# Attention over 2708 nodes on one core: steps of one key tile with all queries, and a step of their own for the last 20 keys

## The chip, the core and the metric

One Trainium2 chip; the kernel runs on one of its cores. TensorE (PE) multiplies matrices into PSUM, ScalarE (ACT) computes functions such as the exponential, VectorE (DVE) and GpSimd (POOL) do elementwise work, SyncE (SP) issues most DMAs. The metric is the device time of one execution in microseconds.

## What is computed

Two layers on a graph of 2708 nodes with 128 features, each followed by a residual sum and a normalisation. The first is a graph convolution applied twice. The second, which takes nearly all of the time, is an attention whose logits get the adjacency matrix added twice:

```python
q = (x @ Wq.T).reshape(d, n, h)          # d = 128 groups ("heads"), n = 2708, h = 8
k = (x @ Wk.T).reshape(d, n, h)
v = (x @ Wv.T).reshape(d, n, h)
a = jnp.einsum('dnh,dmh->dnm', q, k) * scale
a = a + spatial_encoding + edge_encoding  # both are adj
a = jax.nn.softmax(a, axis=2)
out = jnp.einsum('dnm,dmh->dnh', a, v)
```

So there are 128 heads of width 8, each with a full 2708 x 2708 matrix of exponentials.

## The kernel before

`layer0` (lines 80 to 381) loads the transposed adjacency into SBUF as bf16, in tiles of 128 keys, and computes the first layer; `project` writes queries, keys (each value split in bf16 parts, 48 rows and two rows of a guard that stands for the maximum) and values to DRAM; `weigh` (601) turns a third of the adjacency columns into weights exp(2 adj); `attend` (627) is the loop over the heads; `check_sums` looks at the sums of exponentials, `true_guards` and a second `attend` have a body only if a flag says so (here they are skipped), and `finish` (1019) divides, projects and normalises. Each of these is a block in which every engine runs its own instruction list; the order comes from semaphores alone.

In `attend` the keys of a head are 22 tiles of 128 (the last has 20 real rows, `REST`), the queries two halves of 1356 (`HALF`), a half being three chunks of 452 (`CH`) or four quarters of 339 (`QT`). A **step** takes a pair of key tiles with one half of the queries, so a head has 2 x 11 = 22 steps (`STEPS`). On each engine a step is:

- TensorE: six score matmuls (line 852), in pairs on the row bands 0 and 64, one for each key tile, into six PSUM banks; then eight sums (869) of the step before the last, four side by side in column groups, into one bank for each half. Third pairs of scores wait for the small exponential of the step before, the first two for VectorE's additions of the step before.
- VectorE: two additions (802) of twice the adjacency to chunks 0 and 1, from PSUM into the tile `prob`.
- ACT: the small exponential (824) of chunk 2, straight from PSUM, then the large one (827) of chunks 0 and 1 in place.
- GpSimd: the product (770) of chunk 2 with the weights exp(2 adj).

`prob` has three buffers. When a half's sums are complete, in the second step of the next half, VectorE copies them to SBUF (793) and SP stores them; the sums have one bank for each half, so the copy of one half runs while the other accumulates. Heads are written out six at a time (`LOOPED`) in a loop of 21 passes, with the last two heads behind it. SP loads keys for a head while the one before runs, and each half of the queries into both bands.

Of the kernel before, what the change touches and what calls it, by code (L numbers as in the profile page):

```python
# [33 lines left out]
N = 2708  # L34
D = 128
# [11 lines left out]
STEPS = 2 * PAIRS  # L47
# [9 lines left out]
QK_HALF = 3 * PAIRS  # L57
LOOPED = 6
PASSES = HEADS // LOOPED
LEN = LOOPED * STEPS  # L60


def chunk(keep, half, t, c):

    if c < 2:
        return keep["adj_a"][:, half, t // 2, t % 2, c * CH:(c + 1) * CH]
    return keep["adj_b"][:, half, t // 2, t % 2]
# [12 lines left out]
def layer0(nc, dram, keep):  # L80
# [4 lines left out]
    ident = keep["ident"]  # L85
    with ExitStack() as ctx:
# [5 lines left out]

        xs = sb("xs", [128, T, D])
        part = [sb(f"part{k}", [128, T, D], BF16) for k in range(3)]
# [40 lines left out]
        y_out = sem("y_out")  # L135
        block = ctx.enter_context(nc.Block())
# [28 lines left out]
        @block.gpsimd  # L165
        def _(pool):
            for t in range(T):
                r = rows(t)
                if t == FULL:
                    pool.wait_ge(pads, 4)  # L170
                for half in range(2):
                    n0, n1 = half * HALF, min(N, (half + 1) * HALF)
                    n2 = n0 + 2 * CH
                    at = slice(128 * t, 128 * t + r)
                    pool.dma_start(adj_a[0:r, half, t // 2, t % 2], adjT[at, n0:n2]).then_inc(adj_in[t], 16)
                    pool.dma_start(adj_b[0:r, half, t // 2, t % 2, 0:n1 - n2], adjT[at, n2:n1]).then_inc(adj_in[t], 16)
            nc.gpsimd.memset(ident[:], 0.0).then_inc(id_made, 1)
            pool.wait_ge(id_made, 1)
            nc.gpsimd.affine_select(out=ident[:], in_=ident[:], compare_op=ALU.not_equal, fill=1.0, base=0,
                                    pattern=[[-1, 128]], channel_multiplier=1).then_inc(id_made, 1)  # L180

        @block.tensor
        def _(pe):
            def aggregate(rnd, t0, n):
                for t in range(t0, t0 + n):
                    if rnd == 0:
                        pe.wait_ge(adj_in[t], 64)
# [130 lines left out]
        def _(dve):  # L318
# [40 lines left out]
            nc.vector.memset(adj_a[:, :, PAIRS - 1, 1], 0.0).then_inc(pads, 1)  # L359
            nc.vector.memset(adj_b[:, :, PAIRS - 1, 1], 0.0).then_inc(pads, 1)  # L360
            dve.wait_ge(pads, 3)
            nc.vector.memset(adj_b[:, 1, :, :, CH - (NP - N):CH], 0.0).then_inc(pads, 1)
# [238 lines left out]
def weigh(nc, keep):  # L601


    adj_b = keep["adj_b"].rearrange("p h a j n -> p (h a) (j n)")
    weight = keep["weight"][:].rearrange("p h a n -> p (h a) n")
    n = 2 * PAIRS
# [20 lines left out]
def attend(nc, dram, keep, tag, flag=None):  # L627
# [3 lines left out]

    adj_a, weight = keep["adj_a"], keep["weight"]
    with ExitStack() as ctx:
# [8 lines left out]
        k_st = sb("k_st", [128, 2, T * 128], BF16)  # L645
        v_aug = sb("v_aug", [128, 2, T, H + 1])
        o_sb = sb("o_sb", [128, QT])
# [12 lines left out]

        weighed = sem("weighed")
        o_copied = sem("o_copied")
        stores = sem("stores")

        o_out = [sem(f"o_out{j}") for j in range(2)]

        QK0 = 2 * QK_HALF + 1
        PV0 = 2 * T - 4 + 1
# [13 lines left out]
        def halves_multiplied(eng, n):  # L682

            eng.wait_ge(qk, n * QK_HALF + 1)

        def halves_summed(eng, n):

            eng.wait_ge(pv, n * T + 1)
# [6 lines left out]
        def _(sp):  # L695
            with when(sp, flag):
                def load_k(at, par):
                    for band in (0, 64):
                        for r0, n in ((0, 24), (24, 16), (40, 8)):
                            sp.dma_start(k_st[band + r0:band + r0 + n, par, 0:N], kd[0:n, bass.ds(at, N)]).then_inc(k_in[par], 16)  # L700

                def load_q(at, half):
                    w = min(HALF, N - half * HALF)
                    cols = bass.ds(at, w)
                    for band in (0, 64):
                        for j in range(3):
                            sp.dma_start(q_st[band + 8 * j:band + 8 * j + 8, half, 0:w], qd[0:8, cols]).then_inc(q_in[half], 16)
                        for j in range(2):
                            sp.dma_start(q_st[band + 24 + 8 * j:band + 32 + 8 * j, half, 0:w], qd[8:16, cols])\
                              .then_inc(q_in[half], 16)  # L710
                        sp.dma_start(q_st[band + 40:band + ROWS, half, 0:w], qd[16:26, cols]).then_inc(q_in[half], 16)

                def load_v(at, par):
                    sp.dma_start(v_aug[:, par, 0:FULL, 0:H],
                                 vflat[bass.ds(at, FULL * 128 * H)].rearrange("(t p h) -> p t h", p=128, h=H)).then_inc(v_in[par], 16)
                    sp.dma_start(v_aug[0:REST, par, FULL, 0:H],
                                 vflat[bass.ds(at + FULL * 128 * H, REST * H)].rearrange("(p h) -> p h", h=H)).then_inc(v_in[par], 16)

                def store(at, half):

                    for j in range(4):
                        w = min(QT, N - half * HALF - j * QT)
                        sp.dma_start(dram["od"][0:H + 1, bass.ds(at[j], w)],
                                     o_sb[32 * j:32 * j + H + 1, 0:w]).then_inc(o_out[half], 16)

                sp.wait_ge(ready, 2)
                sp.wait_ge(filled, 2)
                def heads(i, n):
                    for k in range(n):
                        par = k % 2  # L730
                        at = i * (LOOPED * N) + k * N
                        done = i * (2 * LOOPED) + 2 * k
                        halves_multiplied(sp, done)
                        load_k(at, par)
                        halves_summed(sp, done)
                        load_v(at * H, par)
                        halves_multiplied(sp, done + 1)
                        load_q(at, 0)
                        sp.wait_ge(o_copied, done + 1)
                        sp.sem_inc(stores, 1)  # L740
                        store([at + j * QT for j in range(4)], 0)
                        halves_multiplied(sp, done + 2)
                        load_q(at + HALF, 1)
                        sp.wait_ge(o_copied, done + 2)
                        sp.sem_inc(stores, 1)
                        store([at + (HALF + j * QT) for j in range(4)], 1)

                passes(sp, heads)
                sp.wait_ge(o_copied, 2 * HEADS + 1)
                store([HEADS * N + j * QT for j in range(4)], 0)  # L750
                sp.wait_ge(o_copied, 2 * HEADS + 2)
                store([HEADS * N + HALF + j * QT for j in range(4)], 1)
                for half in range(2):
                    sp.wait_ge(o_out[half], 64 * (HEADS + 1))

        @block.gpsimd
        def _(pool):
            with when(pool, flag):
                nc.gpsimd.memset(k_st[:], 1.0).then_inc(filled, 1)
                pool.wait_ge(filled, 1)  # L760
                nc.gpsimd.memset(k_st[:, :, N:], 0.0).then_inc(filled, 1)
# [3 lines left out]
                def heads(i, n):  # L765
                    for s in range(n * STEPS):
                        half, pair = s % STEPS // PAIRS, s % PAIRS
                        p = prob[:, buffer(s), :, 2 * CH:]
                        pool.wait_ge(exps, i * (2 * LEN) + EXPS0 + 2 * s + 1)
                        nc.gpsimd.tensor_tensor(p, p, weight[:, half, pair].rearrange("p (j n) -> p j n", n=CH),  # L770
                                                ALU.mult).then_inc(weighed, 1)
# [4 lines left out]
        def _(dve):  # L776
            with when(dve, flag):
# [3 lines left out]
                nc.vector.memset(q_st[:], 0.0)  # L781
                nc.vector.memset(v_aug[:], 0.0).then_inc(ready, 1)
                dve.wait_ge(ready, 1)
                nc.vector.memset(v_aug[0:REST, :, FULL, H:H + 1], 1.0)
                nc.vector.memset(v_aug[:, :, 0:FULL, H:H + 1], 1.0).then_inc(ready, 1)
# [4 lines left out]
                def copy_sums(n_full, n_out, half):  # L790
                    halves_summed(dve, n_full)
# [443 lines left out]
```

## Time and profile before

| | us |
|---|---|
| median of the runs (lowest, highest) | 7411.58 (7410.56, 7416.06) |
| profiled execution | 7409.28 |
| its span, first to last instruction | 7407.4 |
| ACT busy in it | 6982.0 |
| PE busy | 6379.0 |
| VectorE busy | 6313.0 |
| GpSimd busy | 6128.7 |
| steps of the loop | 2816 |

Busy is the union of the records of an engine; on ACT and TensorE one record can begin while the one before still runs, so the sum of the means is more than the busy time. An idle time stands with the instruction that ended it and with what that instruction waited for. The loop over the heads fills the stretch from about 483 to 7286 us.

### The profile page before, as it was taken

The numbers are of one execution on the slowest core, as the hardware profiler recorded it, in microseconds if no ns is written. First come the engines' busy times: TensorE is split into PE (matmuls) and PEld (weight loads), VectorE is DVE, ScalarE is ACT, GpSimd is POOL, SyncE is SP. The second block draws the span as 40 slices with busy tenths as digits, with TensorE's granted clock in tenths as the row PEclk, the third lists the DMA queues.
The fourth block names the chain that finished last, engine by engine and source line by source line (L and its number), as shares of the span: only waits on it lengthen the run. The fifth ranks groups of instructions, "written<-read, shape, count | busy, mean of one in ns | idle before, by whom it ended". The sixth has DMA issues, their size and how long they took to land. (4 is left out here: it accounts for less than half of the span.)

```text
span 7407.4 us, 182261 instructions
## 1 busy us (share of the span) xinstructions
PE 6379.0 (86%) x63676; PEld 2003.2 (27%) x63676; DVE 6313.0 (85%) x6287; ACT 6982.0 (94%) x5852; POOL 6128.7 (83%) x2958
## 2 busy tenths in 40 slices
PE   9658888888888888888888888888888888888886
PEld 4322222222222222222222222222222222222224
DVE  1768888888888888888888888888888888888886
ACT  1469999999999999999999999999999999999994
POOL 2348888888888888888888888888888888888883
PEclk9889999999999999999999999999999999999998
DMA  4531111111111111111111111111111111111113
GB/s 88 171 110 24 27 24 27 24 27 24 27 24 26 24 26 24 25 25 24 27 23 27 23 27 24 27 24 27 23 27 23 27 23 27 23 27 24 27 24 96
DMA packets 561489, 253.69 MB, mean 34 GB/s; under 512 B 404212, under 2 KB 518416, under 8 KB 560452
## 3 DMA queue, kind: packets, MB, share of 16 engines
q1 hardware_dynamic: 548292, 227.07, 16.1%
q0 software_dynamic: 12288, 14.67, 1.1%
q8 instruction: 550, 9.01, 0.5%
q14 instruction: 359, 2.94, 0.1%
HBM read 195.10 MB, written 61.10 MB: 35 GB/s over the span
## 5 line engine op out<-in xcount | busy, mean ns | idle before, releaser
L770 POOL TENSOR_TENSOR prob<-prob,weight 128x904 f32<-128x904 f32 x2816 | 5981.9, 2124 | 835.8 <-ACT prob L824 835.8
L802 DVE SCALAR_TENSOR_TENSOR prob<-adj_a,scores 128x904 f32<-128x904 bf16 x5632 | 5918.1, 1092 | 762.6 <-PE scores L852 751.0
L827 ACT ACTIVATE prob<-prob 128x1808 f32<-128x1808 f32 x2816 | 5913.4, 2100 | 3.3 <-DVE prob L802 3.3
L869 PE MATMUL sums<-prob,v_aug 128*9 128x339 f32 x45088 | 3743.3, 449 | 3.8 <-POOL prob L770 1.7
L824 ACT ACTIVATE prob<-scores 128x904 f32<-128x904 f32 x2816 | 3689.2, 1310 | 24.7 <-PE scores L852 24.7
L852 PE MATMUL scores<-q_st,k_st 50*128 50x452 bf16 x16896 | 2634.4, 359 | 817.2 <-ACT prob L824 785.0
L852 PEld LDWEIGHTS scores<-q_st,k_st 50*128 50x128 bf16 x16896 | 809.1, 92 | 3486.9 <-ACT prob L824 1646.4
L869 PEld LDWEIGHTS sums<-prob,v_aug 128*9 128x9 f32 x45088 | 962.3, 89 | 1555.6 <-issue 1552.6
L572 POOL TENSOR_TENSOR parts<-weight,parts 128x1024 bf16<-128x1024 f32 (+1 forms) x44 | 93.7, 2129 | 271.3 <-DVE parts L552 264.4
L190 PE MATMUL ps<-adj_a,part 128*128 128x452 bf16 x528 | 145.6, 357 | 13.9 <-DMA weight<-in_adjT_dram 11.5
L793 DVE COPY o_sb<-sums 128x339 f32<-128x339 f32 x257 | 131.2, 510 | 25.1 <-PE sums L869 4.4
L519 ACT ACTIVATE parts<-ps 128x1024 bf16<-128x1024 f32 (+1 forms) x44 | 45.5, 1034 | 69.7 <-DMA k_d<-parts 52.1
L544 DVE SCALAR_TENSOR_TENSOR weight<-ps,parts 128x1024 f32<-128x1024 f32 (+1 forms) x44 | 53.7, 1220 | 54.1 <-ACT weight L522 45.2
L1118 ACT COPY zT<-ps 128x1024 f32<-128x1024 f32 (+1 forms) x22 | 21.5, 979 | 81.6 <-PE ps L1090 81.6
L190 PE MATMUL ps<-weight,part 128*128 128x452 bf16 x264 | 93.8, 355 | 0.0
L488 PE MATMUL ps<-wk,yT 128*128 128x512 f32 (+1 forms) x88 | 56.1, 774 | 43.7 <-DVE weight L544 34.9
L527 ACT COPY weight<-ps 128x1024 f32<-128x1024 f32 (+1 forms) x22 | 22.5, 1021 | 51.1 <-DMA v_d<-weight 48.0
L190 PEld LDWEIGHTS ps<-adj_a,part 128*128 128x128 bf16 x528 | 50.6, 97 | 64.9 <-issue 16.2
L297 ACT COPY yT<-ps 128x452 f32<-128x452 f32 x3 | 1.4, 544 | 67.8 <-PE ps L190 67.8
L488 PE MATMUL ps<-wv,yT 128*128 128x512 f32 (+1 forms) x88 | 47.3, 664 | 15.4 <-ACT weight L527 15.4
L371 DVE COPY yT<-ps 128x452 f32<-128x452 f32 (+1 forms) x3 | 1.7, 621 | 67.2 <-PE ps L190 67.2
L1090 PE MATMUL ps<-ident,z 128*128 128x128 f32 (+1 forms) x176 | 24.6, 288 | 38.3 <-DVE z L1138 38.3
(93 smaller groups left out, 736.6 us busy)
## 6 DMA issues: line engine op xcount, KB each, us to landing
k_st<-k_d SPq DMA_DIRECT2D x256, 126.9 KB
q_st<-q_d SPq DMA_DIRECT2D x1280, 21.2 KB
q_st<-q_d SPq DMA_DIRECT2D x1280, 21.1 KB
k_st<-k_d SPq DMA_DIRECT2D x256, 84.6 KB
k_d<-parts SPq DMA_DIRECT2D x10, 1536.0 KB
q_d<-parts SPq DMA_DIRECT2D x10, 1536.0 KB
o_d<-o_sb SPq DMA_DIRECT2D x903, 11.9 KB
z<-o_d SPq DMA_DIRECT2D x21, 576.0 KB, 5.5
```

Source lines behind the costliest of these rows:

```text
L190: last = nc.tensor.matmul(ps[:, c, 0:CH], part[k][:, t, :], chunk(keep, c // 3, t, c % 3), start=(t == 0 and k == 0), stop=(t == T - 1 and ...
L488: last = nc.tensor.matmul(ps[0:rows(t), bank + j, :], lhs, w[c][:, 512 * j:512 * (j + 1)], start=True, stop=True)
L519: nc.scalar.activation(buffer(i)[:, 0:8], by_row(bank(i)), ACT.Copy, scale=sc).then_inc(high, 1)
L544: nc.vector.scalar_tensor_tensor(out=by_row(rem[0:r, i % 2]), in0=by_row(bank(i)), scalar=sc, in1=buffer(i)[:, 0:8], op0=ALU.mult, op1=ALU ...
L572: nc.gpsimd.tensor_tensor(buffer(i)[:, 16:24], by_row(rem[0:rows(t), i % 2]), buffer(i)[:, 8:16], ALU.subtract).then_inc(low, 1)
L770: nc.gpsimd.tensor_tensor(p, p, weight[:, half, pair].rearrange("p (j n) -> p j n", n=CH), ALU.mult).then_inc(weighed, 1)
L793: nc.vector.tensor_copy(o_sb[:], O[:, half, 0:QT]).then_inc(o_copied, 1)
L802: nc.vector.scalar_tensor_tensor(out=prob[:, buffer(s), :, cols], in0=adj_a[:, half, pair, :, cols], scalar=ADJ_GAIN, in1=S[:, 2 * u:2 * u ...
L824: nc.scalar.activation(prob[:, buffer(s), :, 2 * CH:], S[:, 4:6, 0:CH], ACT.Exp).then_inc(exps, 1)
L827: nc.scalar.activation(p, p, ACT.Exp).then_inc(exps, 1)
L852: last = nc.tensor.matmul(S[:, 2 * u + j, 0:CH], k_st[band, par, 128 * t:128 * (t + 1)], q_st[band, half, cols], start=True, stop=True)
L869: last = nc.tensor.matmul(O[32 * g:32 * g + H + 1, half, 0:QT], v_aug[:, par, t, :], prob[:, buffer(s), j, g * QT:(g + 1) * QT], start=(t ...
```

## The change

A step now takes one key tile with all queries: the two row bands hold the two halves of the queries in place of two key tiles. A head has 21 such steps, over the 21 full tiles. The 20 keys left over are a small step of their own, in step 8 of each head: the queries stand in four groups of 339 for each half, and the scores of group g with the 20 keys go to the partitions 32g to 32g + 19. The keys are stored four times for that, each copy at other columns of a block that is zero elsewhere, and eight matmuls add up in two banks; two more add twice the adjacency, multiplied by a matrix with 2 on its diagonal. ACT takes the exponential of both banks in one instruction of 678 elements, and two steps later eight more matmuls add its products with the values to the sums. Queries and sums are now held for a head, not for a half: one copy of both banks in each head's second step, and the queries are double buffered by head.

Besides: the adjacency's layout in SBUF, the padded tile in `layer0` and the loads of the 20 rows change with it; identity matrices are built where they are used (on GpSimd, in `true_guards` outside the conditional body); the buffer for the sums in DRAM begins with two unused heads instead of one. The core of the diff:

```diff
-LEN = LOOPED * STEPS
+LEN = LOOPED * FULL
+LEFT = FULL * 128
+LEFT_AT = 8
...
-    n = 2 * PAIRS
+    n = FULL
...
                     for band in (0, 64):
                         for r0, n in ((0, 24), (24, 16), (40, 8)):
-                            sp.dma_start(k_st[band + r0:band + r0 + n, par, 0:N], kd[0:n, bass.ds(at, N)]).then_inc(k_in[par], 16)
...
+                            sp.dma_start(k_st[band + r0:band + r0 + n, par, 0:LEFT], kd[0:n, bass.ds(at, LEFT)])\
+                              .then_inc(k_in[par], 16)
+                            sp.dma_start(k_left[band + r0:band + r0 + n, par, :, 0:REST],
+                                         kd[0:n, bass.ds(at + LEFT, REST)].rearrange("r (a c) -> r a c", a=1)
+                                         .broadcast_to((n, 4, REST))).then_inc(k_in[par], 16)
...
+                def copy_sums(i, k):
+
+                    summed_before(dve, i, k)
+                    dve.wait_ge(o_out, i * (128 * LOOPED) + 128 * (k + 1))
+                    nc.vector.tensor_copy(o_sb[:], O[:, :, 0:QT]).then_inc(o_copied, 1)
...
                         nc.scalar.activation(prob[:, buffer(s), :, 2 * CH:], S[:, 4:6, 0:CH], ACT.Exp).then_inc(exps, 1)
+                        if s % FULL == LEFT_AT:
+                            k = s // FULL
+                            act.wait_ge(left_qk, i * LOOPED + k + 1)
+                            act.wait_ge(left_pv, i * LOOPED + k + 1)
+                            nc.scalar.activation(prob_left[:], S[:, 0:2, 0:QT], ACT.Exp).then_inc(left_exp, 1)
...
+                    if t == LEFT_AT + 1 and u == 0:
+                        pe.wait_ge(left_exp, i * LOOPED + k + 1)
...
-                    for j in range(2):
-                        t, band = 2 * pair + j, slice(64 * j, 64 * j + ROWS)
-                        last = nc.tensor.matmul(S[:, 2 * u + j, 0:CH], k_st[band, par, 128 * t:128 * (t + 1)],
-                                                q_st[band, half, cols], start=True, stop=True)
+                    for half in range(2):
+                        band = slice(64 * half, 64 * half + ROWS)
+                        last = nc.tensor.matmul(S[:, 2 * u + half, 0:CH], k_st[band, par, 128 * t:128 * (t + 1)],
+                                                q_st[band, par, cols], start=True, stop=True)
...
+                        if t == 0:
+                            pe.wait_ge(o_copied, i * LOOPED + k + 2)
...
+                def left_scores(i, k, s):
+
+                    par = k % 2
+                    pe.wait_ge(added, i * (2 * LEN) + 2 * s + 3)
+                    for g in range(4):
+                        for half in range(2):
+                            band = slice(64 * half, 64 * half + ROWS)
+                            nc.tensor.matmul(S[:, half, 0:QT], k_st[band, par, LEFT + 128 * g:LEFT + 128 * (g + 1)],
+                                             q_st[band, par, g * QT:(g + 1) * QT], start=(g == 0), stop=False)
+                    for half in range(2):
+                        last = nc.tensor.matmul(S[:, half, 0:QT], twice[:], keep["left"][:, half], start=False, stop=True)
+                    last.then_inc(left_qk, 1)
+
+                def left_sums(i, k):
+                    par = k % 2
+                    pe.wait_ge(left_exp, i * LOOPED + k + 1)
+                    for half in range(2):
+                        for g in range(4):
+                            last = nc.tensor.matmul(O[32 * g:32 * g + H + 1, half, 0:QT], v_left[:, par, g, :],
+                                                    prob_left[:, half, :], start=False, stop=False)
+                    last.then_inc(left_pv, 1)
...
-                    for s in range(n * STEPS):
-                        scores(i, s, 0)
-                        scores(i, s, 1)
-                        scores(i, s, 2)
+                    for s in range(n * FULL):
+                        for u in range(3):
+                            scores(i, s, u)
                         sums(i, s - 2, 0)
+                        if s % FULL == LEFT_AT:
+                            left_scores(i, s // FULL, s)
                         sums(i, s - 2, 1)
+                        if s % FULL == LEFT_AT + 2:
+                            left_sums(i, s // FULL)
```

## Rows read from the trace of the kernel before

**Rows 1.** The page: busy time (share) xinstructions, and the granted clock by slice.
```profile
PE 6379.0 (86%) x63676; PEld 2003.2 (27%) x63676; DVE 6313.0 (85%) x6287; ACT 6982.0 (94%) x5852; POOL 6128.7 (83%) x2958
...
PEclk9889999999999999999999999999999999999998
```

**Rows 2.** Costliest groups, 600 to 7150 us: xcount | busy us, mean ns | idle before.
```profile
L770 POOL TENSOR_TENSOR prob<-prob,weight 128x904 f32<-128x904 f32 x2716 | 5769.4, 2124 | 783.3 <-ACT prob L824 783.3
L827 ACT ACTIVATE prob<-prob 128x1808 f32<-128x1808 f32 x2715 | 5724.8, 2109 | 0.0
L802 DVE SCALAR_TENSOR_TENSOR prob<-adj_a,scores 128x904 f32<-128x904 bf16 x5430 | 5706.0, 1092 | 718.7 <-PE scores L852 707.2
L869 PE MATMUL sums<-prob,v_aug 128*9 128x339 f32 x43440 | 3605.4, 449 | 2.1
L824 ACT ACTIVATE prob<-scores 128x904 f32<-128x904 f32 x2716 | 3582.2, 1319 | 0.0
L852 PE MATMUL scores<-q_st,k_st 50*128 50x452 bf16 x16290 | 2538.7, 359 | 775.8 <-ACT prob L824 759.9
```

**Rows 3.** Timeline, two steps from 3000 us: start us, us, engine, line, out<-in xcount.
```profile
3000.69 2.07 ACT L827 ACTIVATE prob<-prob 128x1808 f32<-128x1808 f32 x1
...
3002.29 1.28 ACT L824 ACTIVATE prob<-scores 128x904 f32<-128x904 f32 x1
...
3003.09 2.08 ACT L827 ACTIVATE prob<-prob 128x1808 f32<-128x1808 f32 x1
3003.18 2.10 DVE L802 SCALAR_TENSOR_TENSOR prob<-adj_a,scores 128x904 f32<-128x904 bf16 x2 [0.31 <-PE scores L852]
...
3003.63 0.36 PE L852 MATMUL scores<-q_st,k_st 50*128 50x452 bf16 x2 [0.30 <-ACT prob L824]
...
3003.92 1.33 PE L869 MATMUL sums<-prob,v_aug 128*9 128x339 f32 x16
...
3005.18 0.56 PE L852 MATMUL scores<-q_st,k_st 50*128 50x452 bf16 x4
```

**Rows 4.** Timeline, the loop's second step, where ACT still waits.
```profile
486.94 0.75 PE L852 MATMUL scores<-q_st,k_st 50*128 50x452 bf16 x6
487.35 2.10 DVE L802 SCALAR_TENSOR_TENSOR prob<-adj_a,scores 128x904 f32<-128x904 bf16 x2 [1.33 <-PE scores L852]
...
489.48 1.71 ACT L827 ACTIVATE prob<-prob 128x1808 f32<-128x1808 f32 x1 [0.83 <-DVE prob L802]
```

**Rows 5.** Timeline, a step with a copy of the sums.
```profile
3035.95 1.40 ACT L824 ACTIVATE prob<-scores 128x904 f32<-128x904 f32 x1
...
3036.79 0.51 DVE L793 COPY o_sb<-sums 128x339 f32<-128x339 f32 x1
3037.22 4.26 DVE L802 SCALAR_TENSOR_TENSOR prob<-adj_a,scores 128x904 f32<-128x904 bf16 x4
...
3038.35 1.41 ACT L824 ACTIVATE prob<-scores 128x904 f32<-128x904 f32 x1
...
3039.34 2.02 ACT L827 ACTIVATE prob<-prob 128x1808 f32<-128x1808 f32 x1
```

**Rows 6.** Timeline, the last stage: accumulating matmuls of one tile.
```profile
7330.22 1.95 PE L1100 MATMUL ps<-wo,zT 128*128 128x128 f32 x16
```

**Rows 7.** Timeline, from the last copy's stores to the last stage's first load.
```profile
7286.73 1.35 SPq L723 DMA_DIRECT2D o_d<-o_sb  x4
...
7303.46 0.15 DVE L922 CAST flag<-worst 128x1 int32<-128x1 f32 x1 [0.55 <-POOL worst L928]
7313.54 1.98 SPq L1063 DMA_DIRECT2D z<-o_d  x2
```

**Rows 8.** Timeline, the weights and the preparation ahead of the loop.
```profile
443.44 16.96 ACT L619 ACTIVATE weight<-weight 128x9944 f32<-128x9944 bf16 x5
...
461.83 4.79 POOL L759 MEMSET k_st<- 128x5632 bf16 x1 [34.85 <-POOLq L607]
...
471.08 0.09 DVE L785 MEMSET v_aug<- 128x42 f32 x1
```

More of the change, by code:

```diff
@@ L46 @@
 PAIRS = T // 2
-STEPS = 2 * PAIRS
+OFF = 2 * N
 NB = -(-N // 128)
@@ L91, in sem @@
             return ctx.enter_context(nc.semaphore(name))
+        ident = sb("ident", [128, 128])
         xs = sb("xs", [128, T, D])
+        last_tile = sb("last_tile", [128, NP], BF16)
+        keep["last"] = last_tile
+        left = keep["left"]
         part = [sb(f"part{k}", [128, T, D], BF16) for k in range(3)]
@@ L166, in _ @@
         def _(pool):
[L167 to L170, printed above, removed]
+            for t in range(FULL):
+                at = slice(128 * t, 128 * t + 128)
                 for half in range(2):
@@ L661, in attend @@
         weighed = sem("weighed")
+        id_made = sem("id_made")
         o_copied = sem("o_copied")
         stores = sem("stores")
-        o_out = [sem(f"o_out{j}") for j in range(2)]
-        QK0 = 2 * QK_HALF + 1
-        PV0 = 2 * T - 4 + 1
+        o_out = sem("o_out")
+        left_qk = sem("left_qk")
+        left_exp = sem("left_exp")
+        left_pv = sem("left_pv")
+        QK0 = 3 * FULL + 1
+        PV0 = 2 * FULL - 4 + 1
         EXPS0 = 3
@@ new lines, in left_sums @@
+                def left_sums(i, k):
+                    par = k % 2
+                    pe.wait_ge(left_exp, i * LOOPED + k + 1)
+                    for half in range(2):
+                        for g in range(4):
+                            last = nc.tensor.matmul(O[32 * g:32 * g + H + 1, half, 0:QT], v_left[:, par, g, :],
+                                                    prob_left[:, half, :], start=False, stop=False)
+                    last.then_inc(left_pv, 1)
+                for half in range(2):
+                    for g in range(4):
+                        nc.tensor.matmul(O[32 * g:32 * g + H + 1, half, 0:QT], v_aug[:, 1, 0, :], prob[:, 1, 0, 0:QT],
+                                         start=True, stop=False)
@@ L885, in _ @@
                 passes(pe, heads)
                 for s in (-2, -1):
-                    for j in range(2):
-                        sums(PASSES, (HEADS - PASSES * LOOPED) * STEPS + s, j)
+                    for half in range(2):
+                        sums(PASSES, (HEADS - PASSES * LOOPED) * FULL + s, half)
 def check_sums(nc, dram, flag):
@@ L1051, in finish @@
         out_done = sem("out_done")
+        id_made = sem("id_made_f")
         chain = sem("chain_f")
@@ L1102, in out @@
                 last.then_inc(out_mm, 1)
+            pe.wait_ge(id_made, 2)
             pe.wait_ge(w_in, 16)
@@ L1109, in _ @@
             out(T - 1)
+        @block.gpsimd
+        def _(pool):
+            nc.gpsimd.memset(ident[:], 0.0).then_inc(id_made, 1)
+            pool.wait_ge(id_made, 1)
+            nc.gpsimd.affine_select(out=ident[:], in_=ident[:], compare_op=ALU.not_equal, fill=1.0, base=0,
+                                    pattern=[[-1, 128]], channel_multiplier=1).then_inc(id_made, 1)
         @block.scalar
```

219 lines of the change are left out of this document (112 added, 107 removed).

## The prediction

> **What bounds the kernel now.** I read first the busy line and the slices of the page [rows 1], then the costliest groups of the steady stretch [rows 2], then two steps in order of time [rows 3]. The page has ScalarE (ACT) busy for 94% of the span, ahead of TensorE (86%), VectorE (85%) and GpSimd (83%). In the steady stretch [rows 2] the reader should look at the idle column: the two exponentials have 0.0 us of idle time in 6550 us, while VectorE waited 707 us for scores and TensorE 760 us for ACT. So ACT alone sets the step, and its records overlap (2.11 + 1.32 us in a step that is shorter). The step itself comes from ends, since a start is recorded while the exponential before still runs: the ends of the records in [rows 3] are 3002.76, 3003.57 and 3005.17, so the small exponential (904 elements a partition) costs 0.81 us, the large one (1808) 1.60 us, a step 2.41 us, and a head 22 steps, 53.0 us. 2816 such steps are 6790 of the 7407 us; the clock of TensorE is at its higher level, 2.4 GHz, nearly all through [rows 1].
>
> The other engines run on one loop with a known slack. Call the end of a step's small exponential 0. In [rows 3] (0 is 3003.57) the third pair of scores starts at +0.06, the sums of an older step at +0.35, the first two pairs of scores of the step after next at +1.61, and VectorE's two additions, which began at 3003.18 and took 2.10, begin for that later step at +2.02, one step of 2.41 on, and end at +4.12. The large exponential that needs them ends at +6.42. Unhindered it takes 1.71 us from 0.03 us after the additions [rows 4], so they could end 6.42 - 4.12 - 1.74 = 0.56 us later. That is the slack. [rows 5] supports it in part: there a copy pushed the additions back until the large exponential was recorded as starting just when they ended (3039.34), and yet it ended at 3041.36, 1.60 us after the small one at 3039.76, as always.
>
> **What goes.** A head has 21 steps in place of 22: 2.41 us of ACT less. A step keeps its shapes on every engine (6 score matmuls of 452 columns, 8 sums of 339, two additions, two exponentials, one product), and only which tile and which half a matmul takes is changed, so I leave its cost.
>
> **What comes, walked through.** Now 0 is the end of the small exponential of step 8. The sums of step 6 began at 0.35 - 2.41 = -2.06. Four sums run side by side and a step's 16 matmul records span 1.33 us, of which the last alone is 0.45 [rows 2, 3]: four waves of about 0.29 us, 1.14 together, and 0.11 us more until scores follow (1.26 from 3003.92 to 3005.18). The first half of the sums is therefore through at -1.49, and the group of the 20 keys can start at -1.38; VectorE is done with the two banks that it overwrites at -1.7. Its eight score matmuls run in pairs on two row bands, as before. Six score matmuls took 0.75 us and a pair alone 0.36 [rows 3, 4], so pairs of 452 columns follow one another in 0.195 us and I take 0.15 for 339. Four pairs, one change to all 128 rows at 0.11, two mask matmuls at 0.15: the last starts at -0.52, ends near -0.22. ACT is then still on its own small exponential, so nothing waits. The extra exponential of 678 elements costs by the two lengths of [rows 3] (0.79 us for 904 elements more) 0.81 - 226 x 0.00087 = 0.61 us. All later ACT work moves by **0.61**; the large exponential ends at 2.21.
>
> The Trainium skill, page "ScalarE: Activation LUTs", section "What ACT_TABLE_LOAD costs", has 186 ns + 0.833 ns per element with 93 ns of overlap, which would make this 0.66 us and the sum 6 us worse; no row has this shape.
>
> Next, TensorE. The second half of the sums ends at 0.31, scores could follow at 0.42, but the first scores of step 9 overwrite what the extra exponential reads: they wait until 0.61 + 0.06 = 0.67, where they stood at -0.80 before. Queued behind that wait on TensorE is everything of step 9. Scores end 0.36 later, the additions go from 1.08 to 3.18, and the large exponential of step 9 can end at 3.18 + 1.74 = 4.92; ACT alone would have it at 2.21 + 2.41 = 4.62. Stall **0.30**. Then: sums of step 7 from 1.37, first scores of step 10 at 2.63, its additions from 3.09 (VectorE is busy until then) to 5.19, no stall, large exponential at 7.33; third scores of step 10 at 3.44, sums of step 8 from 3.74 to 4.88. Here the eight extra sums stand, four waves, 1.14 us, to 6.02, and the scores of step 11 come at 6.13. Additions from 6.54 to 8.64, large exponential at 10.38 and not at 7.33 + 2.41 = 9.74. Stall **0.64**. In step 12 the additions end at 10.65, ready for 12.39 where ACT comes to 12.79: the loop has its slack back.
>
> Head boundary: both halves of the sums are now copied at once, and the next head's first sums wait for that copy. The copy of 339 elements occupies VectorE for 0.43 us [rows 5]; an addition of 904 takes 1.03, so 339 more elements are 0.37 us and the copy 0.79. In [rows 5] it starts 0.56 us ahead of the small exponential's end (3037.35), so the additions then go from 0.23 to 2.32, ready for 4.06 where ACT comes to 4.01: stall **0.05**, bounds 0 and 0.2. The sums wait at most until 0.36, where they start anyway. The other copy of each head is gone, and was hidden already.
>
> GpSimd's product (2.12 of each 2.41 us, [rows 2]) follows the small exponential and keeps the same margin. DMAs: a head's queries fall from 24 issues to 12, its keys rise from 6 to 12, values from 2 to 5, stores stay 8; all are issued a whole head ahead and I cost them at nothing, the cover being some 50 us of steps; without it each of the issues would stand on the path at about 0.3 us [rows 7].
>
> Sum for a head: -2.41 + 0.61 + 0.30 + 0.64 + 0.05 = -0.81 us, times 128 = **-104 us**. Once only: one row fewer in the weights, 16.96 us for most of 21 [rows 8], -0.8; at the end a copy longer by 0.37 and four more stores after it at 0.34 each [rows 7], +1.7; GpSimd's longer preparation ahead of the loop, today 4.79 us and done at 467 where VectorE ends its own at 471.2 [rows 8], and four more issues of about 0.3 ahead of the first scores, 0 (0 to +4); the identity that the guard block now builds on GpSimd even when its body is skipped, in the 10 us between flag and last stage [rows 7], +0.7 (0 to +2). Together about +2. The profiled execution took 7409.3 us (span 7407.4): 7307. The median of the runs lies 2.3 us above it: **7310 us**.
>
> **The rivals.** The modes of the array. Scores to sums cost 0.09 us more than a pair's pitch and sums to scores 0.11 [rows 3]; the changes from two bands to all rows and from there to the sums have no row. If each empties the array for 0.36, a whole recorded score pair, the extra exponential ends at 0.79, scores of step 9 start at 0.91, stalls become 0.36 and 0.64: 0.24 us a head worse, 7341. This is the rule of the Trainium skill, "TensorEngine Tiling (Array Packing)", section "Tiling Modes": a change of mode drains the engine. It speaks against this change, and the 0.09 and 0.11 show it cheap where this kernel has it already.
>
> The slack. If ACT does need the additions at its recorded start, as in [rows 5] (2.06 us ahead of its end, not 1.74), the stalls inside a head grow by 0.32 together (the second is counted from an ACT that is already later) and the one at the boundary by 0.32: 0.17 us a head are left, 7391. Against it: the same record is 1.71 us long when nothing runs ahead of it [rows 4], so the longer one is queueing.
>
> The extra sums cost nothing. If TensorE has caught up before them, the 0.64 falls away: 7228. TensorE idles only some 0.3 us a step [rows 3] and needs 1.14, so I doubt it.
>
> Slower: the group of 20 keys runs one matmul after another's end, since all pairs add into the same two banks. At 0.36 us, the recorded length, in place of 0.15, its last result comes at 0.78, the extra exponential ends at 1.54 instead of 0.61, and with the later stalls a head gains 0.12 us: 7428. From a pitch of about 0.35 us this decides. Against it: 16 accumulating matmuls into one bank took 1.95 us [rows 6], 0.12 each, and the sums' waves follow at streaming speed. For it: no row has two bands adding up in two banks.
>
> That the change does not cut the steps can't be: the loops run over 21 in place of 22.
>
> **How the numbers follow.** Forecast 0.55 (7310, some 25 us either way: the extra exponential can cost no more than the small one's 0.81, 26 us, pairs of matmuls between 0.15 and 0.20, the copy's stall between 0 and 0.2); modes 0.14 (7341); slack 0.12 (7391); extra sums free 0.07 (7228); serial group 0.12 (7428). The range from 7255 to 7395 takes in the first three and leaves the last two out, 0.19. A measurement of this kernel tells about 0.2%, 15 us, from no change: below 7397 lie the forecast, modes, free sums and most of the slack case, 0.83; within, the rest of it and the near end of the serial case, 0.06; above 7426, 0.11.
>
> **What would show it.** In the profile after: ACT's large exponentials 2688 in number and 128 new ones of 678 elements; in steps 8, 9 and 11 of a head ends of the large exponential 3.02, 2.71 and 3.05 us apart, all others 2.41; VectorE's waits for scores long in steps 9 and 11; a copy near 0.87 us. A matmul pitch over 0.3 us in the group of 20 keys, or a wait of the extra exponential for scores, would show me wrong, as would stalls outside these three steps.

## The result and the profile after

The changed kernel takes 7374.34 us (median; 7373.36 to 7378.84) beside 7411.64 for the kernel before on the same chip: a ratio of 0.995, with 0.9936 to 0.9965 as its 95% interval. That is 37 us faster where 102 were forecast (7412 to 7310). The profiled execution took 7377.9 us, its span is 7376.1 (before: 7407.4).

The busy line and the clock of the page after, beside [rows 1]:

```profile
PE 6381.1 (87%) x64196; PEld 1990.8 (27%) x64196; DVE 6003.8 (81%) x5907; ACT 6794.1 (92%) x5724; POOL 5864.1 (80%) x2845
...
PEclk9879999999999999999999999999999999999998
```

ACT still leads. The clock's slices differ in one digit; what lies behind it stands below. The costliest groups of the steady stretch, 600 to 7150 us, with the same columns as [rows 2]:

```profile
L823 DVE SCALAR_TENSOR_TENSOR prob<-adj_a,scores 128x904 f32<-128x904 bf16 x5217 | 5451.1, 1092 | 986.7 <-PE scores L877 984.5
L849 ACT ACTIVATE prob<-prob 128x1808 f32<-128x1808 f32 x2608 | 4513.5, 1731 | 117.1 <-DVE prob L823 116.7
...
L841 ACT ACTIVATE prob<-scores 128x904 f32<-128x904 f32 x2609 | 2450.9, 939 | 22.7 <-PE scores L877 22.5
...
L814 DVE COPY o_sb<-sums 128x678 f32<-128x678 f32 x125 | 108.1, 865 | 16.3 <-PE sums L891 2.8
L846 ACT ACTIVATE prob_left<-scores 128x678 f32<-128x678 f32 x124 | 95.6, 771 | 0.0
```

The idle column of ACT, 0.0 in [rows 2], now has 117.1 us of waits for VectorE's additions and 22.7 for scores. In this stretch the forecast had about (0.30 + 0.64 + 0.05) x 124 = 123 us of stalls, so the first number looks like what was forecast. The waits have to be placed before they can be read so. First an ordinary head, steps 8 to 11 (columns as in [rows 3]):

```profile
3047.96 1.73 ACT L849 ACTIVATE prob<-prob 128x1808 f32<-128x1808 f32 x1
...
3049.14 0.76 PE L903 MATMUL scores<-q_st,k_st 50*128 50x339 bf16 x8
3049.57 0.94 ACT L841 ACTIVATE prob<-scores 128x904 f32<-128x904 f32 x1
...
3049.83 0.47 PE L906 MATMUL scores<-left,twice 128*128 128x339 bf16 x2
...
3050.22 0.76 PE L891 MATMUL sums<-prob,v_aug 128*9 128x339 f32 x8
3050.37 0.77 ACT L846 ACTIVATE prob_left<-scores 128x678 f32<-128x678 f32 x1
...
3050.99 1.76 ACT L849 ACTIVATE prob<-prob 128x1808 f32<-128x1808 f32 x1
...
3051.19 0.75 PE L877 MATMUL scores<-q_st,k_st 50*128 50x452 bf16 x6 [0.21 <-ACT prob_left L846]
3051.60 4.12 DVE L823 SCALAR_TENSOR_TENSOR prob<-adj_a,scores 128x904 f32<-128x904 bf16 x4 [1.80 <-PE scores L877]
...
3053.74 1.71 ACT L849 ACTIVATE prob<-prob 128x1808 f32<-128x1808 f32 x1 [0.18 <-DVE prob L823]
...
3055.39 1.32 PE L914 MATMUL sums<-prob_left,v_left 128*9 128x339 f32 x16
...
3056.16 1.70 ACT L849 ACTIVATE prob<-prob 128x1808 f32<-128x1808 f32 x1
...
3056.65 0.75 PE L877 MATMUL scores<-q_st,k_st 50*128 50x452 bf16 x6
3057.05 4.12 DVE L823 SCALAR_TENSOR_TENSOR prob<-adj_a,scores 128x904 f32<-128x904 bf16 x4 [1.34 <-PE scores L877]
...
3059.19 1.71 ACT L849 ACTIVATE prob<-prob 128x1808 f32<-128x1808 f32 x1 [0.52 <-DVE prob L823]
```

The large exponentials end at 3049.69, 3052.75, 3055.45, 3057.86 and 3060.90. Over all 128 heads the median distance of these ends is 3.04 us in step 8, 2.71 in step 9, 3.05 in step 11, 2.44 in step 2 and 2.41 or 2.42 in all others. The forecast had 3.02, 2.71, 3.05, 2.46 and 2.41. The median head is 52.252 us long, 0.827 shorter than before; forecast 0.81. So the walk through a head holds, and the missing 64 us lie outside it. Every sixth head, the one that begins a new pass, is longer: 55.30 us on average. Here is the place where one pass of the loop ends and the next begins:

```profile
3023.43 1.33 PE L891 MATMUL sums<-prob,v_aug 128*9 128x339 f32 x16
...
3025.33 1.76 ACT L849 ACTIVATE prob<-prob 128x1808 f32<-128x1808 f32 x1
...
3027.30 0.80 PE L877 MATMUL scores<-q_st,k_st 50*128 50x452 bf16 x6 [2.54 <-issue]
...
3027.70 2.10 DVE L823 SCALAR_TENSOR_TENSOR prob<-adj_a,scores 128x904 f32<-128x904 bf16 x2 [2.92 <-PE scores L877]
...
3028.02 2.45 PE L891 MATMUL sums<-prob,v_aug 128*9 128x339 f32 x16
3028.13 0.92 ACT L841 ACTIVATE prob<-scores 128x904 f32<-128x904 f32 x1 [1.04 <-PE scores L877]
...
3029.84 1.71 ACT L849 ACTIVATE prob<-prob 128x1808 f32<-128x1808 f32 x1 [0.78 <-DVE prob L823]
...
3033.14 1.71 ACT L849 ACTIVATE prob<-prob 128x1808 f32<-128x1808 f32 x1 [0.61 <-DVE prob L823]
```

TensorE begins the new pass 2.54 us late, and no semaphore held it: the releaser is "issue". The large exponentials end at 3027.09, 3031.55 and 3034.85 in place of 2.41 apart, 2.94 us lost. The view of waits of the same stretch (engine, line, waited for: us in total, times, longest) counts them:

```profile
PE scores L877 <- issue: 51.1, 20, 2.9
```

Twenty of them, one for each time the loop goes round; the kernel before has no such line. The trace also records the instruction behind it, TensorE's branch back to the loop's head: 0.35 us in the kernel before, 2.93 to 3.64 us in the changed one, 59.0 us more over twenty.

The long branch also costs clock. In the kernel before, TensorE's granted clock is 1.00 (2.4 GHz) without a break from 487 to 7290 us. In the changed one it falls to 0.50 (1.2 GHz) behind 15 of the 20 branches, here from 3027.9 to 3031.3, after TensorE has stood idle for 2.54 us; the 16 records of sums at 3028.02 take 2.45 us where the same took 1.33 at 3023.43. The heads that begin these 15 passes are 3.38 us longer than an ordinary one, the other five 2.07, with branches of nearly the same length (3.32 and 3.25 us on average). So the branches cost the loop 61 us in all; by this comparison, an estimate, some 20 of them come through the clock, and a part of each branch is hidden by the loop's slack.

The whole difference of the two spans, -31.3 us, divides as follows. From the first large exponential's end to the last, -44.5 (6751.8 for 6796.3); without the 59.0 of the branches it would be -103.5. Ahead of the loop, +10.6 (the first one ends at 498.4 for 487.8): +1.5 where the weights' load starts (this varies from 207.3 to 210.3 among the kernels run here), +9.3 between that load and the last copy ahead of the weights (243.3 for 233.9 us, in `project`, of which the change touches no line), -0.2 from there. Behind the loop +2.5.

So two questions are left: what makes the branch long, and what makes an unchanged stage slower.

### The profile page after: what moved, and what is told of

Its sections match the earlier page's. It is cut to its first block and busy times, and to the rows that moved or that the text cites. A ratio compares the mean times of both kernels' runs of the same rounds, so it can differ in the third digit from the quotient of the medians.

```text
span 7376.1 us, 180600 instructions
## 1 busy us (share of the span) xinstructions
PE 6381.1 (87%) x64196; PEld 1990.8 (27%) x64196; DVE 6003.8 (81%) x5907; ACT 6794.1 (92%) x5724; POOL 5864.1 (80%) x2845
## 3 DMA queue, kind: packets, MB, share of 16 engines
q14 instruction: 359, 2.94, 0.1%
## 5 line engine op out<-in xcount | busy, mean ns | idle before, releaser
L789 POOL TENSOR_TENSOR prob<-prob,weight 128x904 f32<-128x904 f32 x2688 | 5711.8, 2125 | 1059.8 <-ACT prob L841 1059.8
L823 DVE SCALAR_TENSOR_TENSOR prob<-adj_a,scores 128x904 f32<-128x904 bf16 x5376 | 5617.2, 1092 | 1032.8 <-PE scores L877 1028.0
L849 ACT ACTIVATE prob<-prob 128x1808 f32<-128x1808 f32 x2688 | 4652.4, 1731 | 124.4 <-DVE prob L823 124.0
L891 PE MATMUL sums<-prob,v_aug 128*9 128x339 f32 x43040 | 3613.5, 451 | 8.8 <-DVE o_sb L814 6.7
L877 PE MATMUL scores<-q_st,k_st 50*128 50x452 bf16 x16128 | 2458.3, 360 | 764.8 <-ACT prob L841 559.5
L841 ACT ACTIVATE prob<-scores 128x904 f32<-128x904 f32 x2688 | 2525.5, 940 | 47.0 <-PE scores L877 46.8
L583 POOL TENSOR_TENSOR parts<-weight,parts 128x1024 bf16<-128x1024 f32 (+1 forms) x44 | 93.7, 2130 | 244.8 <-DVE parts L563 237.8
L914 PE MATMUL sums<-prob_left,v_left 128*9 128x339 f32 x2048 | 169.8, 448 | 0.0
L814 DVE COPY o_sb<-sums 128x678 f32<-128x678 f32 x129 | 111.5, 865 | 21.0 <-PE sums L891 7.1
L530 ACT ACTIVATE parts<-ps 128x1024 bf16<-128x1024 f32 (+1 forms) x44 | 45.5, 1034 | 76.4 <-DMA k_d<-parts 59.1
L846 ACT ACTIVATE prob_left<-scores 128x678 f32<-128x678 f32 x128 | 98.7, 771 | 0.0
L903 PE MATMUL scores<-q_st,k_st 50*128 50x339 bf16 x1024 | 97.1, 308 | 0.0
```

The lines of the kernel that those rows point to most:

```text
L583: nc.gpsimd.tensor_tensor(buffer(i)[:, 16:24], by_row(rem[0:rows(t), i % 2]), buffer(i)[:, 8:16], ALU.subtract).then_inc(low, 1)
L789: nc.gpsimd.tensor_tensor(p, p, weight[:, s % FULL], ALU.mult).then_inc(weighed, 1)
L814: nc.vector.tensor_copy(o_sb[:], O[:, :, 0:QT]).then_inc(o_copied, 1)
L823: nc.vector.scalar_tensor_tensor(out=prob[:, buffer(s), :, cols], in0=adj_a[:, t, :, cols], scalar=ADJ_GAIN, in1=S[:, 2 * u:2 * u + 2, 0:C ...
L841: nc.scalar.activation(prob[:, buffer(s), :, 2 * CH:], S[:, 4:6, 0:CH], ACT.Exp).then_inc(exps, 1)
L846: nc.scalar.activation(prob_left[:], S[:, 0:2, 0:QT], ACT.Exp).then_inc(left_exp, 1)
```

## The experiments

**The place of the branch.** Theory A: the branch waits for its target's instructions to be read from DRAM, and whether they are there in time depends on where the loop lies in the blocks of 256 instructions in which they are read. Rival B: the twelve key loads, which SP now issues just there, are in the way. The first kernel changes nothing but the place of TensorE's loop head in its block:

```diff
-    return nc.Fori(0, PASSES, engines=[eng.engine], hint_back_edge=True)
+    slot = {eng.engine: 55} if eng.engine == mybir.EngineType.PE else None
+    return nc.Fori(0, PASSES, engines=[eng.engine], hint_back_edge=True, head_slot=slot)
```

> The changed kernel, with one thing moved: on TensorE the loop over the heads begins at another place of its instruction stream (a fixed slot, 55, of a block of 256 instructions), nothing else differs. Theory A (the lost gain is TensorE waiting for instructions at the loop's branch back, because of where that branch falls in the stream): the 20 branches of about 3.3 us each fall to the 0.35 us of the kernel before, the first steps of every sixth head lose their stalls, some 59 us go, to about 7315 us; the three slow steps of every head (3.04, 2.71 and 3.05 us) stay. Theory B (the new loads of the small key copies, issued at the same time, hold up the instruction fetch): branches stay at about 3.3 us and the time at 7374 to 7378.

Measured: 7327.50 us, ratio 0.9884 (0.9868 to 0.9901). The same place in its trace:

```profile
3004.53 1.33 PE L892 MATMUL sums<-prob,v_aug 128*9 128x339 f32 x16
...
3005.79 0.56 PE L878 MATMUL scores<-q_st,k_st 50*128 50x452 bf16 x4
...
3006.20 2.10 DVE L824 SCALAR_TENSOR_TENSOR prob<-adj_a,scores 128x904 f32<-128x904 bf16 x2 [0.31 <-PE scores L878]
```

The scores of the new pass follow the sums at once, the branches take 0.35 us, the granted clock stays at 1.00 through all passes, and the loop is 6694.2 us long, 102.1 less than before. Median head (52.25) and its three long steps are unchanged. The gain over the changed kernel is 47 us (50.3 by the spans), not 59: 57.6 in the loop, while the weights' load began 1.5 later, `project` again took 243.5 and the end is 5.3 longer.

The second kernel leaves out the six small key loads (and counts six fewer where TensorE waits for keys):

```diff
-                            sp.dma_start(k_left[band + r0:band + r0 + n, par, :, 0:REST],
-                                         kd[0:n, bass.ds(at + LEFT, REST)].rearrange("r (a c) -> r a c", a=1)
-                                         .broadcast_to((n, 4, REST))).then_inc(k_in[par], 16)
```

> The changed kernel without the six loads a head of the small key copies (the scores of the last 20 keys are computed from what the tile was filled with); TensorE's instructions are the same in number and place. Theory A: the branches back stay at 3.3 us and the time within 3 us of the changed kernel. Theory B: they fall to 0.35 us and some 59 us go.

Measured: 7373.22 us in a single run, and in its waits the same line as above:

```profile
PE scores L874 <- issue: 49.7, 20, 2.8
```

B falls: the branches stay at 3.02 to 3.57 us without the six loads, and in the first experiment they were short with all twelve. Then the reverse of the first experiment: the kernel before with its loop head moved, first to 128, then to 218, by the edit of the first experiment with another number. In the compiled program TensorE's loop is 24 blocks and 92 instructions long before the change, 24 blocks and 120 after it (the traces count 6237 and 6265 records of TensorE for a pass, the branch itself with them); a head at 128 puts the branch at 128 + 92 = 220 of its block, one at 218 at 310 - 256 = 54, and the first experiment's 55 put it at 175.

> The kernel before, with the loop's first TensorE instruction at slot 128 of a block, so that the branch back stands at slot 220 of its block as it does, by my count, in the changed kernel. Theory A, if it is the branch's place in its block that decides: the branches of 0.35 us become 3.3 us each, and the time rises by some 50 to 62 us to about 7465. Theory B: no change, 7411.

Measured: 7414.86 us, ratio 1.0004 (0.9994 to 1.0013), branches 0.35 us. My expectation failed: 220 is no bad place. It also shows that fixing the place costs nothing by itself.

> The kernel before with nothing changed but the place of TensorE's loop head in a block of 256 instructions: 218, so that its back branch comes to stand near slot 54, where I work out that the branch of the changed kernel stands. Theory (the place of the branch in its block decides, since the instructions that it goes back to are fetched only once the engine is some way into the block): twenty branches of about 3.3 us in place of 0.35, the time at 7412 + 59 = about 7470. Rival (the long branch belongs to the changed kernel's own traffic or length): branches stay at 0.35 us and the time at 7412.

Measured: 7482.26 us beside 7415.13, ratio 1.0091 (1.0076 to 1.0107), 67 us slower by a number alone. The branches take 2.92 to 3.63 us, 56 us more over twenty, and the clock falls to 0.50 behind 11 of them. The end of a pass and the waits of this kernel:

```profile
3058.14 1.33 PE L870 MATMUL sums<-prob,v_aug 128*9 128x339 f32 x16
...
3061.78 1.31 PE L853 MATMUL scores<-q_st,k_st 50*128 50x452 bf16 x6 [2.31 <-issue]
...
3063.13 0.92 ACT L825 ACTIVATE prob<-scores 128x904 f32<-128x904 f32 x1 [1.32 <-PE scores L853]
```

```profile
PE scores L853 <- issue: 48.0, 20, 2.9
```

That the place decides is shown, in both directions. How it decides is less sure. The trace has the reads of instructions (a queue of its own in the page): in the kernels with short branches the last read before a branch began 9.0 us ahead of it (before, and head at 128) or 4.2 us (head at 55); in those with long ones 13.8 us ahead, and then one begins 0.6 us after the branch has. A pass has 25 such reads, of 16384 bytes each, in every kernel with short branches and 26 in every one with long ones. That fits a target whose read was not begun in time, and suggests that the changed kernel's branch stands near 54. No run shows from which place on it goes well.

The Trainium skill, "Runtime: NRT & Kernel Launch", section "Instruction fetch mechanics", says that instructions come in blocks of 256, read ahead in sequence, and that a taken branch whose target is not at hand forces a read before execution goes on. The long branches of the trace, 2.93 to 3.64 us, agree with it. The short ones of 0.35 us show more than the sequence: their target lies just as far back, 24 blocks, and was at hand all the same. Each pass begins with an instruction that hints at the branch (`hint_back_edge` in the diff); no run leaves it out.

**A term of the sum.** The 0.64 us of step 11 was the largest stall of the sum. If the reason given for it is right, four extra sums at a time should go into the slack:

```diff
-                        if s % FULL == LEFT_AT + 2:
-                            left_sums(i, s // FULL)
+                        if s % FULL in (LEFT_AT + 3, LEFT_AT + 5):
+                            left_sums(i, s // FULL, (s % FULL - LEFT_AT - 3) // 2)
```

(`left_sums` now does one half of the queries; the loop head stands at 55.)

> The changed kernel with TensorE's loop head placed as in the earlier run (55), and the eight extra sums parted: the four of the first half of the queries in step 11 of a head, the four of the second half in step 13, in place of all eight in step 10. Theory (the step of the prediction that put 0.64 us on eight sums standing in one step ahead of the next scores): with four at a time the loop's slack takes nearly all of it, the large exponential's end in step 11 comes 2.41 to 2.46 us after that of step 10 and none of the later steps is longer than 2.5; a head falls from 52.25 to about 51.69 us and the time from 7327 by 71 us to about 7256. Rival (each sum on TensorE delays the scores whatever step it stands in): two stalls of about 0.32, the head stays at 52.25 and the time at about 7327.

Measured: 7256.61 us, ratio 0.9785 (0.9772 to 0.9798), the median head 51.69. Steps 11 to 13 of a head:

```profile
3060.76 1.70 ACT L850 ACTIVATE prob<-prob 128x1808 f32<-128x1808 f32 x1
...
3062.36 0.75 PE L914 MATMUL sums<-prob_left,v_left 128*9 128x339 f32 x8
...
3063.05 0.75 PE L878 MATMUL scores<-q_st,k_st 50*128 50x452 bf16 x6
3063.17 1.71 ACT L850 ACTIVATE prob<-prob 128x1808 f32<-128x1808 f32 x1
...
3063.45 4.11 DVE L824 SCALAR_TENSOR_TENSOR prob<-adj_a,scores 128x904 f32<-128x904 bf16 x4 [0.83 <-PE scores L878]
```

VectorE still waits 0.83 us for scores behind the four extra sums, but the large exponentials end at 3062.46 and 3064.88, 2.42 apart: the slack takes it. Behind that, 0.06 is left in step 14 (2.47). The edit also moves the sums to later steps, and no run moves all eight together, so the parting alone is not shown to be what helps.

**The slower projection.** No line of `project` is changed, so its cause must be where its data lie. First the sums' buffer in DRAM, which the change made larger, enlarged in the kernel before:

```diff
-            "vd": scratch("v_d", [N, CW]), "od": scratch("o_d", [H + 1, N + G])}
+            "vd": scratch("v_d", [N, CW]), "od": scratch("o_d", [H + 1, 2 * N + G])}
```

> The kernel before with the DRAM buffer of the sums enlarged by one head, as the change does; nothing writes or reads the added part. It asks where some 9 us ahead of the loop went, mostly in the projection, whose code the change leaves alone: if the buffers' places in DRAM slow its stores, the first large exponential of the loop ends some 9 us later than in the kernel before (498 instead of 488 us); if it is the layout of SBUF or chance, it stays at 488 within 2 us.

Measured: 7414.6 us in a single run, the stretch 234.8 us: not the cause. Next SBUF. The change takes a tile off two large buffers and replaces a 512-byte one by a table of 1356, so in the compiled program the projection's weights and its buffer `parts` start at an address that leaves 288 when divided by 512 (32 by 64), where it was 0. A padding of 52 bytes behind the table makes the remainder by 64 zero:

```diff
-                "left": ctx.enter_context(nc.sbuf_tensor("left", [128, 2, QT], BF16)),
+                "left": ctx.enter_context(nc.sbuf_tensor("left", [128, 2 * QT + 26], BF16))[:, 0:2 * QT]
+                .rearrange("p (h n) -> p h n", h=2),
```

> The changed kernel with 52 bytes a partition of padding behind the new table of the 20 keys, which moves every buffer allocated after it by 32 bytes, among them the projection's 'parts' and weights, from an address that leaves 32 when divided by 64 to one that leaves 0, as in the kernel before. Theory (the projection's stores are slower from the shifted address): the stretch from the load of its weights to the last copy of the weights' last row falls from 243 to about 234 us, the whole from 7374 to about 7365; the long loop branches stay. Rival (another cause): 243 us and 7374.

> Both edits together on the changed kernel: TensorE's loop head at 55 with the extra sums in steps 11 and 13, and the padding of 52 bytes. If both theories hold: 7256 - 9 = about 7247 us, which is 164 below the kernel before; with the parted sums alone about 7256; with the padding alone about 7318; with neither 7327.

Measured, on the changed kernel: 7379.94 us (one run), 243.6 us for the stretch; on the one with parted sums: 7257.15 us beside 7256.61 without the padding, ratio 0.9787 (0.9774 to 0.98), stretch 244.8. The padding does nothing. But the remainder by 512 was still 320. The next two kernels make it 0 in the kernel with parted sums (122 in place of 26 in the edit above), and 32 in the kernel before (its identity as 136 columns, of which 128 are used):

> The kernel of the parted sums (loop head 55, extra sums in steps 11 and 13) with 244 bytes of padding a partition behind the new table of the 20 keys, so that the projection's weights and its buffer 'parts' start at an address that 512 divides, as they do in the kernel before; the padding of the earlier run gave 320 left over. Theory (the projection's stores of 512 bytes a piece are slower where each piece lies across two such units): the stretch from the load of its weights to the last copy of the weights' last row falls from some 245 to about 235 us and the time from 7256.6 to about 7247. Rival (the place in SBUF has no part in it): 245 us and 7256.

> The kernel before with 32 bytes a partition of padding behind its identity, so that its buffers from there on start at an address that leaves 32 when divided by 512, as close as the changed kernel's. Theory (place in SBUF): its projection stretch grows from 234 to about 243 us and the time from 7415 to about 7424. Rival: 234 us and 7415.

Measured: 7241.87 us where the same kernel without padding had 7256.61, ratio 0.9767 (0.975 to 0.9783), 172 us under the kernel before and the fastest of all, and the stretch 235.6 us for 245.9 (these are 10.3 of the 15 us; 2.0 more lie where its load starts, 3.8 behind the loop); and 7427.37 us (one run) for the shifted kernel before beside 7414.05, its stretch 243.6. The first of the copies that ACT makes in the projection shows where it goes (line, engine, operation, tiles, count | busy, mean ns | idle before, by what). In order: the changed kernel, the one with 244 bytes of padding, the shifted kernel before:

```profile
L530 ACT ACTIVATE parts<-ps 128x1024 bf16<-128x1024 f32 (+1 forms) x44 | 45.5, 1034 | 76.4 <-DMA k_d<-parts 59.1 <-PE ps L499 17.2
```

```profile
L530 ACT ACTIVATE parts<-ps 128x1024 bf16<-128x1024 f32 (+1 forms) x44 | 45.4, 1033 | 71.3 <-DMA k_d<-parts 52.7 <-PE ps L499 18.6
```

```profile
L519 ACT ACTIVATE parts<-ps 128x1024 bf16<-128x1024 f32 (+1 forms) x44 | 45.5, 1033 | 77.8 <-DMA k_d<-parts 59.8 <-PE ps L488 17.9
```

The copies themselves take the same; the waits for the buffer's stores are 59.1 and 59.8 us at the shifted addresses and 52.7 at a multiple of 512. The packets of the stores show it too: each of the twenty large stores of `parts`, 3072 pieces of 512 bytes, ends its last piece 5.67 us after its issue (median) in every kernel with remainder 0 and 6.53 to 6.55 us after it in every other one. Over all kernels the stretch is 243.3 to 245.9 us at remainders of 32, 288 and 320, and 233.9 to 235.6 at 0. The place in SBUF is the cause, by some 9 us. The Trainium skill, "DMA: Bandwidth & Descriptors", section "How a descriptor splits into AXI transactions", has a transfer that does not start at a multiple of 256 bytes split so that it fetches bytes it doesn't use. The runs agree with that; they don't tell 256 from 512, since no remainder tried was a multiple of 256 but 0.

**Both places restored, and nothing else.** The changed kernel with the loop head at 55 and the 244 bytes:

> The changed kernel with all its instructions where they are, and only the two places of memory put as in the kernel before: TensorE's loop head at 55, so that the back branch is short, and 244 bytes of padding behind the new table, so that the projection's buffers start at a multiple of 512. Theory (these two are all that the prediction's sum lacked): 7327.5 less 9 to 15 us, about 7316; the sum of the prediction, which had neither, is 7310. If something else of the size were missing the time would stay above 7325.

Measured: 7311.06 us (7308.07 to 7312.09), ratio 0.9861 (0.9845 to 0.9877). The forecast was 7310. The gain over the first experiment, 16.4 us, is above the 9 to 15 expected: by the spans 7.9 lie in the stretch, 2.7 where its load starts and 5.3 behind the loop. The last two vary from kernel to kernel for a cause that was not tried, so that the time comes within 1 us of the forecast is in part luck.

## Why the prediction was right and wrong

- **Goes, 2.41 a head:** right. 2688 large exponentials in place of 2816, each step 2.41.
- **Extra exponential, 0.61:** 0.63 (3.04 - 2.41; in the rows, 0.63 from the small one's end at 3050.51 to 3051.14). The estimate by the Trainium skill, "ScalarE: Activation LUTs", section "What ACT_TABLE_LOAD costs", was 0.66; the measured 0.63 lies between.
- **Group of 20 keys waits for nothing:** right. Four pairs of score matmuls follow one another in (0.76 - 0.31) / 3 = 0.15 us, with 0.31 the mean record of one; the masks start at 3049.83, 0.69 after the first pair, so the change to all rows cost 0.09. That is the 0.15 and 0.11 of the walk. The rivals of the modes (0.36) and of the serial group (0.36) fall with these rows.
- **Stall of step 9, 0.30:** right, 0.30, with the scores waiting 0.21 for the extra exponential and VectorE 1.80 for them.
- **Stall of step 11, 0.64:** right, 0.64. The kernel that parts the eight sums and sets them later loses it, which agrees with the reason given; that standing together is the whole of it is not shown. The rival that made them free falls.
- **Slack of 0.56:** right. With 0.24, steps 9 and 11 would have been longer by 0.32 together.
- **Copy at the boundary, 0.05:** 0.03 (2.44), the copy's record 865 ns as said.
- **Behind the loop, +1.7 and +0.7:** +2.5 in this pair, but that is not shown to be these terms: in the kernel before and its four variants, with the same code there, the stretch is 123.4 to 127.3 us long.
- **The step that failed:** "a step keeps its shapes ... so I leave its cost", with the sum made as one head times 128. It gave no term to the turn of the loop, which happens 20 times outside any step that I walked through, and took it over from the kernel before at 0.35 us. The change makes TensorE's list 28 instructions longer for each pass and moves it, and the turn's branches became 59 us dearer (61 in the loop, the falls of the clock with them). What decided was the place: the same list with another place gave 0.35 us again. The text did name the sign ("stalls outside these three steps"), but gave it neither a mechanism nor a price, and none of the rivals was this one; the nearest in time, the slack at 7391, had another cause.
- **The second that failed:** "once only ... about +2" took the projection as it was since its code is unchanged. Its buffers moved, +9.3 us.

The range from 7255 to 7395 held the time, but for a reason that was not in it.

## What to carry to other kernels

Price the turn of a hardware loop as a term of its own whenever a change lengthens or moves the instruction list inside or ahead of it: here 20 turns at 0.35 or at some 3.3 us each, to be read from the releaser "issue" at the first instruction of a pass. When a buffer early in SBUF changes its size, look at the start of every buffer behind it that DMAs use, unchanged stages included. And a walk through one period tells about the period alone: compare the sum with a direct reading of period times count before the rest is explained.

## What the runs showed of the hardware

- A taken back branch on TensorE took 0.35 us or 2.9 to 3.9 us in these kernels by the place of the loop in its blocks of instructions alone; a kernel was 67 us slower by nothing else.
- Behind 11 to 15 of the 20 long branches of a kernel TensorE's granted clock fell to 0.50; in the kernels with short ones it stayed at 1.00 through the passes.
- A store of 3072 pieces of 512 bytes from SBUF took 5.67 us at an address that 512 divides and 6.53 to 6.55 us at a remainder of 32, 288 or 320; a stage of 234 us with twenty of them became about 9 us longer.
- Left open: behind the loop, where the last two heads are written out, one or both are longer than an ordinary head in every kernel, in the one before too (56.8 us for 53.1). From the last large exponential on, the rest is 130.6 to 133.5 us long in the three changed kernels with the loop head at 55 and shifted buffers and 125.7 to 127.2 in the other changed ones. Neither cause was tried.
